# Causal attention: masking the exponentials by position on GpSimd in place of a mask added to the scores

**Profile.** The page is one execution under the profiler, slowest core; times in us unless marked ns, Lnnn a source line. Parts: engine busy times, 40 slices in busy tenths (PEclk is TensorE's granted clock), DMA queues, the critical chain, the costliest instruction groups (busy, mean ns, idle before and its releaser), DMA issues.

```text
span 1021.6 us, 21498 instructions
## 1 busy us (share of the span) xinstructions
PE 951.7 (93%) x7851; PEld 735.2 (72%) x7851; DVE 633.2 (62%) x1852; ACT 429.2 (42%) x839; POOL 308.3 (30%) x391
## 2 busy tenths in 40 slices
PE   6999988999989999899999988999999988999996
PEld 3788855777758788688888844666666457888885
DVE  6676546778667877764444368777776258544444
ACT  1333314777634246324554402444444323355552
POOL 5572002004226157007665302000000010466631
PEclk9999997999999999799999999999999699999999
DMA  7900000000000000001111020000000010011114
GB/s 236 283 2 1 2 1 1 1 2 2 2 1 2 2 21 12 11 3 48 44 45 38 22 73 1 1 2 2 1 2 2 1 42 2 26 45 45 46 27 124
DMA packets 27731, 31.23 MB, mean 31 GB/s; under 512 B 5999, under 2 KB 20214, under 8 KB 27632
## 3 DMA queue, kind: packets, MB, share of 16 engines
q1 hardware_dynamic: 22640, 20.55, 6.6%
q0 software_dynamic: 4992, 9.32, 3.5%
HBM read 22.51 MB, written 8.26 MB: 30 GB/s over the span
## 4 chain that ended last, share of the span: by engine, by line
PE 75%; DVE 16%; issue 3%; ACT 3%; POOL 1%; DMA 1%; SPq 0%; DVEq 0%; POOLq 0%; ACTq 0%
PE banks0to L1926 9%; PE bank L1442 9%; PE banks0to L1402 5%; PE banks0to L841 5%; PE banks0to L1403 5%; PE banks0to L1404 4%; PE bank L1428 4%; PE bank L2000 4%; PE banks0to L849 4%; PE bank L119 3%; PE bank L1952 3%; PE bank L860 3%; PE banks0to L1921 3%; PE bank L1940 2%; DVE expert_sum L578 2%
## 5 line engine op out<-in xcount | busy, mean ns | idle before, releaser
L1110 DVE TENSOR_TENSOR hidden<-silu_gate,banks0to 128x512 f32<-128x512 f32 x110 | 75.5, 687 | 142.7 <-PE banks0to L1404 141.0
L1859 ACT ACTIVATE normed_T<-banks0to 128x1024 f32<-128x1024 f32 x80 | 81.9, 1023 | 102.5 <-PE banks0to L1926 102.0
L1651 DVE TENSOR_REDUCE score_max<-banks0to 128x8 f32<-128x1024 f32 x80 | 98.0, 1225 | 41.5 <-PE banks0to L1926 37.2
L1331 ACT COPY hidden<-bank 128x512 f32<-128x512 f32 x110 | 64.6, 587 | 132.7 <-PE bank L1428 132.7
L1442 PE MATMUL bank<-l_w,hidden 128*128 (+1 forms) x880 | 117.6, 277 | 2.7 <-ACT hidden L1331 2.7
L1442 PEld LDWEIGHTS bank<-l_w,hidden 128*128 128x128 f32 x880 | 109.6, 193 | 13.1 <-ACT hidden L1331 3.6
L1293 POOL DMA_INDIRECT stacks_and_choice<-l_ffn_normed,v_tokens x78 | 75.6, 969 | 110.2 <-DVE v_tokens L1280 86.2
L1305 POOL DMA_INDIRECT l_ffn_results<-normed_T,v_tokens x78 | 78.3, 1004 | 73.8 <-DVE normed_T L1131 43.2
L204 POOL TENSOR_TENSOR ln_rstd<-ln_var_eps,minus_half 128x4 f32<-128x4 f32 x24 | 25.4, 1060 | 237.3 <-DVE ln_var_eps L197 237.3
L578 DVE SCALAR_TENSOR_TENSOR expert_sum<-bank,gate,expert_sum 128x128 f32<-128x128 f32 x224 | 63.0, 343 | 49.2 <-PE bank L860 47.5
L119 PE MATMUL bank<-ident_bf 128*128 128x512 bf16 (+1 forms) x290 | 81.1, 402 | 8.9 <-issue 5.0
(11 more groups left out here) (289 smaller groups left out, 1903.8 us busy)
## 6 DMA issues: line engine op xcount, KB each, us to landing
l_w<-in_L_ffn_w_e SPq DMA_DIRECT2D x2, 2048.0 KB, 13.3
stacks_and_choice<-l_ffn_results SPq DMA_DIRECT2D x8, 512.0 KB, 5.4
l_w<-in_L_ffn_w SPq DMA_DIRECT2D x1, 2048.0 KB, 10.2
l_ffn_normed<-stacks_and_choice SPq DMA_DIRECT2D x7, 256.0 KB, 2.3
stacks_and_choice<-l_ffn_normed,v_tokens POOLq DMA_INDIRECT x78, 2.6
l_ffn_results<-normed_T,v_tokens POOLq DMA_INDIRECT x78, 2.3
x_tokens<-in_L_attn_x SPq DMA_DIRECT2D x4, 256.0 KB, 4.0
out_x<-x_tokens SPq DMA_DIRECT2D x4, 256.0 KB, 2.3
```

Source lines behind the costliest of these rows:

```text
L1651: v.reduce_max(out, net.scores[:, 0].rearrange("p r (c k) -> p r c k", c=CH), AX.X).then_inc(self.amax.sem, 1)
L1859: nc.scalar.activation(net.pT[:, i % 2, :, :], net.scores[:, 1], ACT.Exp).then_inc(self.exps.sem, 1)
```

**Timings so far.**

| what | value |
|---|---|
| device time, median of 3 runs | 1024.12 us (1018.19 to 1024.28) |
| the profiled execution: own time, span | 1023.4 us, 1021.6 us |
| busy: TensorE, VectorE, ScalarE, GpSimd | 951.7, 633.2, 429.2, 308.3 us |
| mean granted TensorE clock over the span | 0.971 |
| causal attention, 691.3 to 715.6 us (a steady turn of 24.3 us): TensorE, VectorE, ScalarE, GpSimd busy | 23.29, 19.03, 11.17, 0.73 us |
| granted clock in each stretch from 618.0 to 788.0 us | 1.00 |
| granted clock, 788.0 to 812.0 and 812.0 to 830.0 us (the last turn) | 0.78, 0.82 |

**Task.**

```
scores = einsum('bhqd,bhkd->bhqk', Qh, Kh)            # 16 heads of 8 channels, 8 x 256 tokens
scores = (scores + einsum('bhqd,qkd->bhqk', Qh, rel_k_table[idx])) / sqrt(8)
scores = where(tril, scores, -1e9)
attn   = softmax(scores)
out    = einsum('bhqk,bhkd->bhqd', attn, Vh) + einsum('bhqk,qkd->bhqd', attn, rel_v_table[idx])
```

**Modification.** The key scores of a masked unit are no longer given their mask: the two identity products fall away, and the eight score products start the banks themselves. After the exponential of such a unit, GpSimd sets to zero, in place in `pT`, what isn't allowed (an `affine_select` over 128 x 1024 elements, by position), and the values wait for it. There are four such passes a turn. The query scores keep their mask products, and so do all filler products.

```diff
+        self.masked = Tally(net, "attn_masked", sum(2 for qt, kt in self.pairs if qt == kt)) if rel else None
...
     def gpsimd(self, pool):
...
             g.tensor_tensor(xt, xt, self.w["bias"].unsqueeze(1).to_broadcast([P, TPB, D]),
                             ALU.add).then_inc(self.biased.sem, 1)
+            for i, (qt, kt, u) in enumerate(self.units if self.rel else ()):
+                if qt == kt:
+                    pool.wait_ge(self.exps.sem, self.exps.at(n, i + 1))
+                    part = net.pT[:, i % 2, :, :].rearrange("p r (c q) -> p (r c) q", c=CH)
+                    g.affine_select(out=part, in_=part, compare_op=ALU.is_ge, fill=0.0, base=-2,
+                                    pattern=[[0, 2 * CH], [1, P]],
+                                    channel_multiplier=-1).then_inc(self.masked.sem, 1)
...
         def key_scores(n, b, i):
...
-            score(1, net.kT[:, b, kt], net.qTm[:, qt], u, w["maskT"] if kt == qt else None).then_inc(self.b_scored.sem, 1)
+            score(1, net.kT[:, b, kt], net.qTm[:, qt], u, None).then_inc(self.b_scored.sem, 1)
...
         def values(n, b, i):
...
             pe.wait_ge(self.exps.sem, self.exps.at(n, i + 1))
+            if self.rel and qt == kt:
+                pe.wait_ge(self.masked.sem, self.masked.at(n, sum(1 for q, k, _ in self.units[:i + 1] if q == k)))
```

More of the change, by code:

```diff
@@ L1800, in gpsimd @@
         self.biased.prime(pool)
+        if self.rel:
+            self.masked.prime(pool)
         self.spread.gpsimd(pool)
```

**After the run.** Run time went up by 3.6%.

The change makes the kernel slower: median 1060.03 us (1055.12 to 1068.34, 4 runs) against 1024.2 us, a ratio of 1.036 with a 95% interval of 1.030 to 1.041. The profiled execution took 1055.83 us, its span is 1054.0 us, and its mean granted clock is 0.926 where the one before had 0.971. 1021 us had been predicted.

What follows compares the result with a forecast made beforehand. TensorE was taken to set the pace, busy 23.3 of 24.3 us a turn. Seven turns at -0.2 us (-2.1 + 0.55 + 1.35) and -2 us in the last gave -3.5 us: 1021 us, within 1014 to 1032 in eight of ten cases.

Steps and rivals of the forecast that it cites:

- The likeliest case: Whole kernel: 1021 us; chance 0.70 of ending within 1% of the kernel before.
- the new waits: TensorE's waits for GpSimd: 1.4 us from exponential to values, adding 0.55 us at unit 1 and 1.35 us at the last.
- the less likely case: Whole kernel slower by over 1%, chance 0.21; a lost TensorE clock was named the strongest way there.
- strongest rival: TensorE loses its clock in every turn: 8 us for each of six turns, about 1070 us; slower had chance 0.21.
- the longest wait: Before the last unit's values: TensorE idle some 1.4 us at once, which could cost it its clock.
- The second unit's values: Unit 1, without TensorE work to cover the pass: values slip 0.75 us, of which a 0.2 us VectorE wait returns some.
- The GpSimd pass: Between exponential and values, over 128x1024: 1.16 us; a pass of 2 us would give about 1033 us.
- The removed products: Two identity products before each of four masked key scores: 0.53 us a pair, 2.1 us a turn, all on TensorE's path.
- The sum at full clock: A steady attention turn: -2.1 + 0.55 + 1.35 = -0.2 us.

**Why the prediction was wrong.**

**The outcome.** The likeliest case was 1021 us, with the clock as before; the kernel took 1060.0 us. The main cause is TensorE's clock. The values of a masked unit now wait for GpSimd; at full clock TensorE stands still for 0.84 us before the second unit's values and for 1.40 us before the last unit's. It was granted 1.2 instead of 2.4 GHz for 102.4 us of the attention stage, against 17.1 us before. With filler products in both waits, and everything else of the change kept, the clock was 1.00 all through that stage and the kernel took 1024.1 us, a ratio to before of 1.001 (0.997 to 1.006).

**The step that failed** is the one that left the clock out of the sum: it priced the new waits in idle time alone, and put the fall of the clock aside as the less likely case (0.21 for slower by over 1%). The runs showed the fall in five of the first seven turns. The prediction had named it as its strongest rival, about 8 us a turn in six turns and 1070 us in all; measured were 6 to 7.5 us in each of the five turns. It also tied the fall to the longest wait, the 1.4 us before the last values, as the turn of before that lost its clock had had gaps of 1.3 and 0.5 us. The runs showed another place: with fillers in the 0.84 us alone the kernel took 1029.1 us, with fillers in the 1.40 us alone still 1054.0 us. And the gaps of 1.3 and 0.5 us stand before the last turn of the kernel with both waits filled as well, where the clock stayed at 1.00. For another kernel, whose bf16 products of 512 columns go round the banks of PSUM, the Trainium skill ("TensorE: Matmul & The Clock Gate", section "A second HAM failure mode: psum-queue depth-cycling") tells that TensorE idled for a moment between groups of matmuls often enough for its clock to swing between the two levels. The trace agrees in that: the clock fell five times in seven turns with no wait over 1.4 us, and TensorE was busy 21.4 of 24 us in the stretch up to the first fall.

**The new waits** were forecast in time from the end of the exponential to the values. Before the last unit's that was put at 1.4 us, 1.35 us more than before; it measured 1.31 us (709.56 to 710.87 us), and TensorE's idle time there went from 0.22 to 1.40 us. The second unit's values were put 0.75 us later and came 0.91 us later (1.56 us behind the exponential instead of 0.65 us), with TensorE idle for 0.84 us. The GpSimd pass was estimated at 1.16 us and took 1.14 us on average: 1.34 us at the second unit in the first six turns, where a copy of VectorE's ran at its start, and 1.09 to 1.10 us elsewhere.

**The removed products** were put at 2.1 us a turn, all of it on the path. With them out and nothing in their place a turn at full clock took 22.72 us instead of 24.33 us, 1.61 us less: TensorE was busy 1.9 us less, and it waited 0.17 us for a maximum and 0.13 us longer for the attended tokens of VectorE.

**The sum at full clock** came out at -0.2 us a turn and measured +0.18 us (24.51 for 24.33 us): TensorE was busy 1.85 us less, where 2.1 us had been put, and idle 2.03 us more, where 0.55 and 1.35 us had been. So the sum missed by 0.4 us a turn, some 3 us in all, and isn't what failed. GpSimd has a price of its own that the prediction didn't name: with neither mask nor pass a turn took 22.72 us, and with the passes made over a buffer that nobody waits for, 23.71 us, because a pass holds up instructions of VectorE, one of 0.18 us up to 0.72 us. In the changed kernel TensorE waits 0.35 us for the attended tokens, as before, so there this delay is covered by the new waits. The Trainium skill ("GPSIMD Engine Reference", section "1. Specifications") says that the two engines share their interfaces to SBUF and collide when VectorE has two SBUF inputs or works in a 2-port mode. The trace agrees for two instructions with two inputs in SBUF (0.49 for 0.29 us, 0.72 for 0.18 us); in which mode a third ran, with one tensor as input (0.74 for 0.23 us), no run shows.

**Ruled out, and what isn't.** GpSimd's passes don't lower the clock by themselves: with both waits filled it made all of them and the clock stayed at 1.00, and with the passes made over a buffer that nobody waits for the traced run kept it for six turns. The missing identity products aren't needed for the fall: with them back and the pass kept, the clock fell in each of the first seven turns, and the kernel took 1089.6 us. But they seem to have a part: with them out, no pass, and no wait over 0.48 us in a full turn, the traced run still lost its clock in two of the first seven turns, some 14 us each, where the traced run of the kernel before lost it in none. That rests on one trace of each. How much of the change's 102.4 us comes from the missing products and how much from the waits isn't known.

**Open.** Why the shorter of the two waits tips the clock in most turns and the longer in few wasn't tested. Ahead of the short one, in the same turn, lies a wait of 0.45 us for VectorE, 4 us earlier, and around it stand the products of 32 rows; either may count. The longer half-clock stretches of the changed kernel (17 to 20 us, against some 14 us with the last wait filled) suggest that the last wait also keeps the clock from coming back; that rests on one trace each.

**What to carry over.**

When a change moves work off TensorE into a chain that TensorE then waits for, price the clock with the wait: here waits that came to 2.2 us a turn of 24 cost 0.2 us a turn at full clock, net of the products removed, and the kernel lost 36 us in all once the clock fell. Put fillers into the new wait in the same change and look at the granted clock before judging it; filling the shorter wait, not the longer, brought nearly all of it back here. Taking products out of TensorE may itself bring its clock down in some turns, so look at the clock of that kernel too. And a removal is worth what a kernel without it measures: products put at 2.1 us a turn on the busiest engine gave 1.6 us.

**What the runs showed of the hardware.**

- With the wait of 1.40 us open and the one of 0.84 us filled, TensorE was idle 2.2 us in a turn at full clock, and the clock fell in two of the first seven turns, for less than 4 us each. With 0.84 us open and 1.40 us filled it was idle 1.7 us, and the clock fell in five of the seven, for some 14 us each. With the passes over another buffer a turn had 1.48 us at one place and 0.17 to 0.45 us at three others, and kept the full clock for six turns. So the idle time of a turn in total doesn't tell whether the clock falls.
- In the first seven turns, four of the five falls in the changed kernel, all five with fillers before the last unit's values alone, and both with neither mask nor pass came within 2.4 us after the start of the second unit's values.
- A GpSimd instruction over SBUF can stretch a short VectorE instruction to its own end: 0.23 to 0.74, 0.29 to 0.49 and 0.18 to 0.72 us; a reciprocal inside a pass kept its 0.25 us. In the other direction, the pass went from 1.09 to 1.34 us where a VectorE copy overlapped its start.
- Handing over from GpSimd to TensorE took 0.15 us (710.72 to 710.87 us), from ScalarE to GpSimd 0.07 us (709.56 to 709.63 us).
